# Four-headed attention layer on eight cores: how far scores, bends and exponentials run ahead of the transposes

**Profiler page.** The page is one execution under the profiler, slowest core; times in us unless marked ns, Lnnn a source line. Parts: engine busy times, 40 slices in busy tenths (PEclk is TensorE's granted clock), DMA queues, the critical chain, the costliest instruction groups (busy, mean ns, idle before and its releaser), DMA issues.

```text
span 711.0 us, 11535 instructions; the slowest of 8 cores (706.6 to 711.0 us)
## 1 busy us (share of the span) xinstructions
PE 640.1 (90%) x4556; PEld 458.9 (65%) x4556; DVE 566.1 (80%) x1015; ACT 571.3 (80%) x627; POOL 15.9 (2%) x29
## 2 busy tenths in 40 slices
PE   3688896878879999999999999999999998789995
PEld 2666574734357777777777777777777776545542
DVE  2688896789778878778778788878778876699994
ACT  3799994599858987887887788878877873999993
POOL 5100000000000000000000000000000001000000
PEclk9999999689999999999999999999999999999998
DMA  9994000000000000000000000000000000000001
GB/s 173 89 87 36 1 1 1 1 1 1 1 1 0 1 1 1 2 0 1 2 1 1 0 2 1 1 1 1 2 1 1 1 1 1 1 1 0 1 1 30
DMA packets 5141, 8.05 MB, mean 11 GB/s; under 512 B 2464, under 2 KB 2464, under 8 KB 4960
## 3 DMA queue, kind: packets, MB, share of 16 engines
q0 software_dynamic: 2304, 4.20, 7.1%
q1 hardware_dynamic: 2640, 2.66, 1.5%
q10 hardware_dynamic: 144, 0.46, 0.2%
HBM read 19.38 MB, written 0.52 MB: 28 GB/s over the span
## 4 chain that ended last, share of the span: by engine, by line
PE 54%; ACT 9%; DVE 7%; issue 2%; DVEq 0%
PE ps L857 17%; PE ps L840 16%; PE ps L820 8%; PE ps L821 8%; ACT probs L1207 3%; ACT probs L1210 2%; ACT probs_t L1214 2%; PE ps L870 2%; PE ps L1172 2%; DVE folded_in L1306 1%; DVE probs_t L1290 1%; DVE mixed L1306 1%; DVE probs L1018 1%; DVE probs_t L1018 1%; PE ps L337 1%
## 5 line engine op out<-in xcount | busy, mean ns | idle before, releaser
L1029 DVE COPY turned<-ps 128x512 f32<-128x512 f32 x224 | 147.4, 687 | 62.0 <-PE ps L840 61.1
L857 PE MATMUL ps<-turned,node_bufs 128*64 128x256 f32 x1280 | 159.2, 392 | 2.6 <-ACT folded_in L950 2.6
L857 PEld LDWEIGHTS ps<-turned,node_bufs 128*64 128x64 f32 x1280 | 87.8, 139 | 53.2 <-issue 19.3
L820 PE MATMUL ps<-feat_high,query 128*128 128x512 f32 x256 | 106.2, 415 | 0.9 <-DVE query L452 0.3
L821 PE MATMUL ps<-feat_low,query 128*128 128x512 f32 x256 | 100.4, 392 | 0.0
L940 ACT ACTIVATE turned<-ps 128x512 f32<-128x512 f32 x96 | 56.2, 609 | 47.1 <-PE ps L840 47.1
L840 PE MATMUL ps<-ident,probs_t 128*128 128x128 f32 x688 | 90.2, 276 | 2.0 <-ACT probs_t L932 1.3
L840 PEld LDWEIGHTS ps<-ident,probs_t 128*128 128x128 f32 x688 | 76.3, 141 | 22.2 <-ACT probs_t L932 8.3
L840 PE MATMUL ps<-ident,probs 128*128 128x128 f32 x592 | 79.8, 282 | 9.1 <-ACT probs L932 7.8
L932 ACT ACTIVATE probs_t<-probs_t 128x2048 f32<-128x2048 f32 x43 | 86.1, 2003 | 0.0
L840 PEld LDWEIGHTS ps<-ident,probs 128*128 128x128 f32 x592 | 67.9, 144 | 26.4 <-issue 12.2
(11 more groups left out here) (182 smaller groups left out, 917.2 us busy)
## 6 DMA issues: line engine op xcount, KB each, us to landing
mask<-in_adj POOLq DMA_DIRECT2D x16, 256.0 KB, 33.4
probs_t<-in_x_turned SPq DMA_DIRECT2D x1, 1024.0 KB, 11.8
node_bufs<-in_x SPq DMA_DIRECT2D x1, 512.0 KB, 16.2
out<-tmp_a SPq DMA_DIRECT2D x4, 128.0 KB, 2.1
kept_sb<-in_kept ACTq DMA_DIRECT2D x1, 454.0 KB, 4.3
tmp_a<-in_upper SPq DMA_DIRECT2D x1, 256.0 KB, 15.8
tmp_b<-in_lower SPq DMA_DIRECT2D x1, 161.0 KB, 5.0
tmp_b<-in_biases SPq DMA_DIRECT2D x1, 130.0 KB, 19.4
```

What stands on the lines that cost most here:

```text
L820: pe.matmul(ps[:, cols], own, feat_high[:, cols], start=True, stop=False)
L857: mm = pe.matmul(ps[half:half + D, O0:O0 + 2 * P], nodes[layer][:, j, :], turned[:, p % 2, j, :], start=(j < 2), stop=(j >= T - 2))
L1029: dve.tensor_copy(turned[:, p % 2, c * GROUP:(c + 1) * GROUP, n % 2 * P:(n % 2 + 1) * P], bank(r.at["turn", n, c]).rearrange("p (a b) -> p ...
```

**Timings so far.**

| what | value |
|---|---|
| median of 3 timed runs | 715.81 us (712.91 to 720.27) |
| the profiled execution, its own time | 712.77 us |
| its span on the slowest core | 711.0 us (706.6 to 711.0 over the cores) |
| PE busy | 640.1 us, 90% of the span |
| DVE busy | 566.1 us, 80% |
| ACT busy | 571.3 us, 80% |
| first and last scores of the four-headed layer (line 820) | 210.1 and 571.6 us |
| mask pass, one half (line 1018) | 1224 and 1276 ns |
| bend, exponential (lines 917 and 932) | 2005 and 2003 ns each |

**Task.**

```python
def _L2_gnn_ref(x, edge_index, Wv, bv, Wq, bq, Wk, bk):       # H = 4 heads, D = O = 64
    dk = sqrt(x.shape[-1])
    v = einsum('bnd,hdo->bhno', x, Wv) + bv[None, :, None, :]
    q = einsum('bnd,hdo->bhno', x, Wq) + bq[None, :, None, :]
    k = einsum('bnd,hdo->bhno', x, Wk) + bk[None, :, None, :]
    scores = einsum('bhno,bhmo->bhnm', q, k) / dk             # per head 2048 x 2048
    scores = leaky_relu(scores, 0.2)
    scores = scores + (-1e10 * (1.0 - edge_index))[:, None, :, :]
    prop = softmax(scores, axis=-1)
    feats = einsum('bhnm,bhmo->bhno', prop, v)
    out = mean(feats, axis=1)
    return leaky_relu(out, 0.2)
...
x = _layernorm(x + _L0_gnn_ref(x, adj, ...))    # layer 0: one head, by rows
x = _layernorm(x + _L1_gnn_ref(x, adj, ...))    # layer 1: by columns
x = _layernorm(x + _L2_gnn_ref(x, adj, ...))    # layer 2: four heads, by rows (ATTEND)
x = _layernorm(x + _L3_gnn_ref(x, adj, ...))    # layer 3: cosine, by columns
```

**Change tried.** In the four-headed layer the scores run three tiles ahead of the transposes instead of four, so three sets of scores and masks stand ahead of the first transposes and the fourth goes into step 0. The bends run two ahead in place of three, and the first exponential stands right behind the first bend, ahead of the second. The number of instructions, the buffers and the other layers stay as they are.

```diff
-        AHEAD = {NODES: 3, ATTEND: 4}
+        AHEAD = {NODES: 3, ATTEND: 3}
...
             for n in range(G):
-                scores(n)
+                if n < AHEAD[layer]:
+                    scores(n)
                 if n > 0 or not heads:
                     own_tensor(pe, layer, n)
...
             prepared(act, layer)
             bend(0)
-            bend(1)
             if not heads:
+                bend(1)
                 bend(2)
             exp(0)
-            bend(2 if heads else 3)
+            bend(1 if heads else 3)
             for n in range(r.steps):
...
-                bend(n + (3 if heads else 4))
+                bend(n + (2 if heads else 4))
...
             ahead = AHEAD[layer]
             for n in range(G):
                 if heads:
-                    add_mask(n)
+                    if n < ahead:
+                        add_mask(n)
                     own_vector(dve, layer, n)
                     continue
```

**Predicted.** TensorE was taken as the bound through the body of the four-headed layer. Gains of 0.3 us at its start and 0.6 at its end, about 0.9 us of 715.81, gave 714.9 us, range 712.0 to 717.8.

**Outcome.** The edit hardly moved the run time (-0.26%).

The changed kernel takes 713.12 us at the median against 714.82 us of the kernel before, measured beside it. The ratio is 0.9974 (95% interval 0.9963 to 0.9985), that is 1.9 us less (1.1 to 2.6). The prediction was 714.9 us, 0.9 us less than the 715.81 known then. For the timed executions the span of every core is on record as well. Their mean over the eight cores is 708.1 us in 19 executions of the changed kernel and 709.5 us in 34 of the kernel before, which were measured beside the first four experiments: 1.3 us less (95% interval 0.9 to 1.7). Left out of these means and of the ratios are a few executions in which the cores of a die ran at a lower clock throughout and the kernel took up to 60 us longer.

A forecast was written before the change was run, and what follows sets the result against it.

The forecast's parts named there:

- its two terms: Four-headed layer: 0.3 us gained at its start and 0.6 us at its end, about 0.9 us together.
- the body doesn't move: Body of the four-headed layer: TensorE busy all 60.00 us of the window, scores and bends both shift a tile, nothing changes.
- the scores taken out of the fill come back at the end: One set of scores, 1.94 us, leaves the layer's start; step 60 carries scores again, so only TensorE's idle time is gained.
- Fill 0.3: Layer's first steps: ScalarE, behind there, has one bend less to do by then, worth perhaps 0.3 us.
- drain 0.6: Layer's end: TensorE's 0.66 us idle in the window 580 to 585 may go, counted as 0.6 us.
- the prediction's mechanism: Layer's end: idle around a ScalarE copy behind an exponential may go with that exponential sooner relative to TensorE; 0.66 us.
- the 0.85 us wait before the first transposes: Layer's start: this wait of 0.85 us stays almost whole, as TensorE too reaches the first transposes sooner.
- the first exponential doesn't hold the transposes up: Layer's start: the first exponential, at 219.10 behind two bends, comes a bend earlier and doesn't hold up transposes near 220.7.
- The slow side that the prediction named: Start or end: ScalarE's smaller lead delays transposes up to 2 us or holds a bank; about 718 us; over 1% slower 0.03.

The follow-up runs named there:

- the first four experiments: Kernel before with step 61's copy first, 0.9995; changed with exponential back, 1.0010; before with 2.5 us extra matmuls, 1.0022; changed with 0.9 us extra, 0.9994.
- a second pair of executions: Both kernels unchanged, measured and profiled again: kernel before ratio 0.9995, changed kernel ratio 0.9977 (0.9962 to 0.9992).
- these eight executions: Profiled executions of both kernels, twice each (changed 0.9974 and 0.9977), and of the four edited kernels (0.9995, 1.0010, 1.0022, 0.9994).

**Why the prediction was right, and what it left out.**

**The cause of the measured outcome.** The changed kernel is 1.9 us faster (ratio 0.9974, interval 0.9963 to 0.9985). Two things make this up. The four-headed layer itself is 0.96 us shorter (386.57 in place of 387.54 us on cores at full clock), of which 0.85 us is a wait of TensorE that is gone from step 61 of its 64. What comes behind it, whose code is the same, is shorter by 1.2 us in the mean of the cores (1.6 in a second pair of executions), since most cores no longer have their TensorE clock at half behind an idle of 2.28 us near the end of the last layer. The two sum to 2.1 and 2.4 us as a mean over cores in the two pairs. The slowest core's time gains less where it is a core that kept the stretch, as in both profiled executions of the changed kernel (spans 710.2 and 709.5 us against 711.0 and 711.4).

**Time and direction: right, for a part of the reason.** The forecast was 714.9 us within 712.0 to 717.8, 0.9 us faster than before, all of it in the four-headed layer. It came out at 713.12 us, 1.9 us faster. The layer's 0.9 us measured 0.96; the other half of the gain the forecast did not have, and its range of 2.9 us to either side took that in. That the layer's sum fits so closely is in part luck, as its two terms were off in opposite directions (below).

**That the body doesn't move: right.** The prediction argued that scores and bends shift together and TensorE is busy all the time. In a window of 60 us within the body TensorE is busy for all 60.00 us in either kernel, and from step 3 to step 60 the steps of both kernels stand at a constant distance of 1.91 us.

**That the scores taken out of the fill come back at the end: right.** The move was sized at 1.94 us from the start of a set of scores to the next transposes; the set gave 1.80 us back in step 60. This is the step that matters most: the first transposes start 2.66 us sooner (2.5 had been forecast), and 0.1 us of it is left at the end. A start that comes sooner on the engine that is the bound is a gain only as far as that engine had been idle.

**Fill 0.3, drain 0.6: right in kind, both off in size.** The fill is the time ahead of the first transposes and in the first steps, the drain the last steps. Drain: 0.85 us. With ScalarE's copy put ahead of its exponential in step 61 of the kernel before, and nothing else changed, the layer fell from 387.54 to 386.68 us. TensorE waited for a PSUM bank: three banks carry the transposed chunks, the fourth chunk needs the bank of the first, and ScalarE emptied it only after a 2.0 us exponential. The change removes that wait without aiming at it, since step 60's set of scores brings TensorE later to the transposes of step 61: ScalarE's exponential now starts 2.21 us ahead of them in place of 0.43. That is the prediction's mechanism, the exponential sooner relative to TensorE. The prediction took the idle time alone, 0.66 us. Cut in two by this wait, the 16 transposes also take 1.53 and 0.66 us in place of 2.00 in one piece, 0.19 us more, and the two make up the 0.85. Fill: 0.1 us. Here a step of the prediction missed. It kept the 0.85 us wait before the first transposes almost whole and put 0.3 us on ScalarE's having one bend less to do, an estimate that no row showed. The wait shrank to 0.33 us, and ScalarE, far from giving time back, took it: in steps 1 and 2 TensorE waited 0.29 and 0.55 us for banks that ScalarE empties, where the kernel before had waited once, 0.32 us, for VectorE, and 0.75 us of the 2.66 us lead was gone by step 3.

**That the first exponential doesn't hold the transposes up: right with the change, and it is the change's third part that makes it so.** With the exponential put back behind the second bend, the small per-head products were done at 219.12 us and the transposes started at 219.99 us, held by the exponential, 0.82 us later. The layer was 1.51 us longer than with the change on all eight cores, of which the remaining 0.7 us came from a stretch at half clock behind that wait, and the kernel was no faster than before (ratio 1.0010, 0.9997 to 1.0023). The slow side that the prediction named, ScalarE's smaller lead making transposes wait at the start, is thus real; the third part of the change, the first exponential ahead of the second bend, keeps it away. It doesn't do so wholly for the clock: on 7 of 24 cores with the early exponential the clock still fell to half at the layer's start, on none of 32 cores with the order of the kernel before. Where it did in the changed kernel itself, the layer took 387.3 in place of 386.6 us.

**The step that was missing.** The prediction ended its sum at the end of the four-headed layer, as if the rest took as long whenever it is reached. It doesn't: the rest took 113.6 and 114.2 us (mean of the cores) in two executions of the kernel before, and 112.4 and 112.5 in two of the changed one. Behind TensorE's idle of 2.28 us near the end of the last layer its clock can stand at half for 3.4 us. This late stretch costs 1.70 us on a core that has it (24 matmuls in 7.08 or 5.38 us), and it stood on 16 of 16 cores before and on 3 of 16 after.

**What decides on it.** It is the moment, not the order of work. The kernel before, with 2.5 us of extra matmuls in the four-headed layer and its order kept, lost the stretch on 4 of 8 cores, and got 1.6 us slower for the 2.5. The changed kernel with 0.9 us of extra matmuls got it back on all four cores whose layer then took 387.5 us, as before. In all 64 profiled cores of these eight executions, the places at which the granted clock can change were laid against the end of the 2.28 us idle. On the 42 cores that have the stretch, the clock fell between 0.2 us before and 1.3 us behind that end. On the 22 others there is no change to read; the distances between the clock's other changes on the same core, carried on to the idle, put no place into this range. The bounds of the range were read from these same traces. Counted from the first scores of the four-headed layer, the places differ from core to core and from execution to execution. Where they fell into the same late part of their range (the first of them 1.9 to 2.3 us behind these scores), the kernel before had the stretch on 9 of 9 cores and the changed one on 0 of 13: the shorter layer brings the idle out of reach of such a place. By the Trainium skill (TensorE: Matmul & The Clock Gate, Part 1: The HAM clock gate) the window in which activity is judged is free-running and does not restart with a kernel; the trace agrees, with one program showing the stretch on 4 of 8 cores and not on the other 4.

**What stays open.** Shortening the layer by 0.86 us through step 61 alone left the stretch on 7 of 8 cores, though its layer is within 0.11 us of the changed kernel's 386.57. On those seven cores the places of the clock fell earlier than on any undisturbed core of the changed kernel; on the eighth one fell as late as there, and it lost the stretch. That fits, but it was one execution, and part of the 16 to 3 may be luck of the profiled executions: a late place stood on 13 of 16 cores of the changed kernel and on 9 of 16 of the kernel before, with the same code up to there. The timed executions bound this. The layer's 0.96 us alone would be a ratio of 0.9987. The interval of the first comparison (0.9963 to 0.9985) just leaves it out, that of the second (0.9962 to 0.9992) just holds it. The mean span of the eight cores fell by 1.3 us (0.9 to 1.7) in the first and by 2.4 us (1.9 to 2.9) in the second. By these spans something beyond the layer's gain is there in the second comparison, and it may be next to nothing in the first; how much of it a further measurement would find is not settled.

**What to carry to other kernels.**

Before counting a shorter fill as a gain, follow the moved work to where it comes back: lay the steps of two traces over each other and see which distance survives to the end of the stage. When a stage gets shorter by less than a clock stretch costs, look at the granted clock in the stages behind it, on all cores, before giving the whole difference to the edit. A wait of the bound engine on a buffer that a second engine empties late is found by the order of that engine's instructions; here one reordered copy took 0.86 us off the layer, where the whole change of distances took 0.96.

**What the hardware showed that was not expected.**

- A single TensorE idle of 2.28 us, with TensorE busy for all of the 4 us before and behind it, was followed by 3.4 us at half clock on 42 of 64 cores, which stretched 5.38 us of matmuls to 7.08. At the start of the four-headed layer, where TensorE had only small products (128x4) and then an idle of 1.14 us, the same happened on 8 of 8 cores, against 7 of 24 where the idle was 0.33 us.
- 2.5 us of extra TensorE work in a stage that TensorE bounds cost the kernel 1.6 us (0.8 to 2.4), since half of the cores lost a half-clock stretch later by coming to it at another moment.
